# Two graph-attention layers on eight cores: the second graph's layer-0 inverses by ScalarE's logarithm and exponential

## The chip, the cores and the metric

The kernel runs on the 8 cores of one Trainium2 chip. Each core takes two of the 16 graphs and works alone; there is no exchange between cores. The metric is the device time of the slowest core in microseconds (us). A core's engines are TensorE (PE), VectorE (DVE), ScalarE (ACT), GpSimd (POOL) and SyncE (SP, which only issues DMAs).

## What is computed

Per graph, 512 nodes with 256 features and a 512x512 adjacency matrix of zeros and ones. Layer 0 has one head, layer 1 has eight.

```python
# layer 0
q = x @ Wq + bq;  k = x @ Wk + bk
scores = where(adj == 0, -1e18, q k^T / 16)
attn = where(adj == 0, 0, softmax(scores))
x = layer_norm(x + (attn @ x) @ Wc)
# layer 1, eight heads of 32
logits = q k^T / sqrt(32) + log(clip(adj, 1e-8))
x = layer_norm(x + softmax(logits) @ v @ Wo.T + bo)
```

## The kernel before

The nodes of a graph are four tiles of 128 (T = 4). For layer 0 the kernel multiplies x by the context weights ahead (`U`, with a column of ones in front), takes exponentials of the scores, turns them, and in `context0(g, t)` (TensorE, L660 to L667) multiplies the weights of tile t by `U`: eight matmuls of 257 columns (four products, each counted twice by the profile) into one of four PSUM banks called misc. Column 0 of the bank is the softmax denominator, the other 256 the unnormalised context.

VectorE's `context0(g, t)` empties the bank. L1101 limits the denominator from below by 1e-30 into `den0`, L1103 takes the reciprocal into `rden0`, L1105 multiplies the context by it and adds the input rows into X, which is what frees the bank, and L1109 takes the statistics for the layer norm. `front_step[g]` is a semaphore that counts two steps per tile, one for each of `den0` and `rden0`:

```python
dve.tensor_scalar(den0[g][:, t:t + 1], bank[:, 0:1], TINY, None, ALU.max).then_inc(front_step[g], 1)
dve.wait_ge(front_step[g], 2 * t + 1)
dve.reciprocal(rden0[g][:, t:t + 1], den0[g][:, t:t + 1]).then_inc(front_step[g], 1)
dve.wait_ge(front_step[g], 2 * t + 2)
```

After the four tiles come `stats0` (L1115) and on GpSimd one over the standard deviation, then `norm0` (L1120).

The order of all work is written out by hand in the table ORDER. Each engine walks it and takes the steps for which it has a function; an engine's own instructions are in that order, and only semaphores tie the engines together. The second graph's layer 0 is woven into the first graph's layer 1. Around the change the table reads as follows (g first; `max1` is a 32-deep matmul of one head's scores, L710, whose row maxima VectorE takes, L1126):

```python
(1, 'exp0', 3), (0, 'max1', 0, 2), (0, 'max1', 0, 3), (0, 'max1', 0, 4), (1, 'context0', 0),
(0, 'log'), (0, 'max1', 0, 5), (0, 'max1', 0, 6), (0, 'max1', 0, 7), (1, 'context0', 1), (0, 'max1', 0, 8),
(0, 'max1', 0, 9), (0, 'seed1', 0, 0), (0, 'k1', 1), (1, 'turn0', 2), (1, 'turn0', 3), (0, 'max1', 0, 10),
```

then the maxima 11 to 13, `context0(1, 2)`, the maxima 14 and 15, `context0(1, 3)`, `stats0(1)`, `mrow1(0, 0)` (L716, the 16 maxima transposed for the first four heads), `q1(0, 1)` and so on. The misc banks are given out in a ring in this same order, so that a step waits for the drain of the fourth step before it. `log` is ScalarE's logarithm of two tiles of ADJ (L943), `seed1` its copy of them into the score banks (L957), ahead of the layer-1 score matmuls (L746). `k1` and `q1` project the keys and queries of layer 1 (L612); ScalarE writes the high part, K1H or Q1H (L856), VectorE the low part, K1L or Q1L (L1068). From K1L, GpSimd issues the DMAs that stack the keys (L476); from Q1L, SP those of the queries. L912 and L913 are ScalarE's transposed rows XNH and X, L936 its exponentials PR of layer 1.

Of the kernel before, what the change touches and what calls it, by code (L numbers as in the profile page):

```python
# [15 lines left out]
ALU = mybir.AluOpType  # L16
ACT = mybir.ActivationFunctionType
# [3 lines left out]
P = 128  # L21
# [10 lines left out]
TINY = 1e-30  # L32
# [75 lines left out]
    "q1": "dve", "k1": "dve", "v": "act", "max1": "dve", "mrow1": "dve", "project": "dve",  # L108
}

DRAINED_AT = {"score0": "exp0"}

SPLIT = ("q0", "q1", "k1")
# [2 lines left out]
class MiscBanks:  # L116


    def __init__(self, order):
# [17 lines left out]
        for s in self.uses:  # L137
            fills += s[1] != "scores1"
            self.fills[s] = fills
        for s in sorted((s for s in self.uses if s[1] != "scores1"), key=lambda s: place[(s[0], DRAINED_AT.get(s[1], s[1])) + s[2:]]):  # L140
            e = MISC_DRAIN[s[1]]
# [29 lines left out]
def two_layer_graph_attention(nc, x, x_t, adj_t, wq0_t, wk0_t, wq0, wk0, wc0, wq1_t, wk1_t,  # L171
# [24 lines left out]
    with ExitStack() as ctx:  # L196
        def sb(name, shape, dt=F32):
            return ctx.enter_context(nc.sbuf_tensor(name, shape, dt))
# [4 lines left out]
        def sem(name):  # L203
            return ctx.enter_context(nc.semaphore(name))

        def sb_each(name, shape, dt=F32):
            return [sb(f"{name}_{g}", shape, dt) for g in range(B)]

        def sem_each(name):
            return [sem(f"{name}_{g}") for g in range(B)]  # L210
# [5 lines left out]
        ones_r = sb("ones_r", [P, P], F32R)  # L216
        minus_half = sb("minus_half", [P, T])
        eps = sb("eps", [P, T])
        scratch = sb("scratch", [P, 1])


# [49 lines left out]
        den0, rden0 = sb_each("den0", [P, T]), sb_each("rden0", [P, T])  # L271
# [43 lines left out]
        consts_set = sem("consts_set")  # L315
# [23 lines left out]
        front_step = sem_each("front_step")  # L339
# [39 lines left out]

        FOLDED_LOADS, REST_LOADS = 2, 4  # L380
        FILLERS, MORE_FILLERS = 9, 1
        CONSTS = 8
        POOL_SPLITS = (1,)
        block = ctx.enter_context(nc.Block())

# [6 lines left out]
        def misc_bank(*step):  # L392
            return MISC[misc.bank(step)]

        def wait_filled(eng, *step):

            eng.wait_ge(misc_filled, misc.filled(step))

        def wait_drained(eng, *step):

            engine, count = misc.emptied(step)
            eng.wait_ge(misc_drained[engine], count)
# [132 lines left out]
        def _(pe):  # L535
# [8 lines left out]
            def keep_busy(times):  # L544

                for _ in range(times):
                    pe.matmul(ST[0][:], masked_bf[:], bank_cover[:], start=True, stop=True)  # L547
# [12 lines left out]
            def times_bias(n, weights, bias):  # L560
                for c in range(C):
                    for e in range(C):
                        mm = pe.matmul(BIASES0[:, C * n + c:C * n + c + 1], weights[:, e, P * c:P * (c + 1)],
                                       cols[:, bias, e:e + 1], start=(e == 0), stop=(e == C - 1))
                return mm

            times_bias(0, WKT, BQ0).then_inc(biases_multiplied, 1)
            pe.wait_ge(consts_set, CONSTS)
            keep_busy(MORE_FILLERS)
# [262 lines left out]
        def _(act):  # L832
# [51 lines left out]
            def context_rows(g, t):  # L884
                wait_filled(act, g, "u", t)
                act.copy(U[g][:, t, 1:1 + D + 2], misc_bank(g, "u", t)[:, 0:D + 2]).then_inc(misc_drained["act"], 1)

            def floor(g):

                wait_drained(act, g, "u", T - 1)  # L890
                act.activation(bounds0[g][:, :, FLOOR], U[g][:, :, 1 + D], ACT.Identity,
                               bias=floor_bias[:, 0:1]).then_inc(floor0_ready[g], 1)
# [100 lines left out]
            def part_high_output(g, t):  # L993
                act.wait_ge(part_normalised, t + 1)
                act.copy(OTH[g][:, GROUPS - 1, quarter(t)], sums_v[:, quarter(t)]).then_inc(part_high, 1)

            follow({
                "prepare": prepare, "split": split, "q0": q0, "u": context_rows, "floor": floor,
                "exp0": exp0, "turn0": weights_turned, "transpose": rows_transposed, "q1": q1, "k1": k1, "v": values, "scores1": exp1,
                "log": log_adjacency, "seed1": seed1,  # L1000
                "inverse": inverse, "high_output": high_output,
                "part": part_high_output, "stats1": rstd1_of_pair,
# [4 lines left out]
        def _(dve):  # L1007
# [3 lines left out]
                dve.memset(part[:, :, D + 1:D + 2].bitcast(F32), 0.0).then_inc(consts_set, 1)  # L1011
            dve.memset(minus_half[:], -0.5).then_inc(consts_set, 1)
            dve.memset(eps[:], LN_EPS).then_inc(consts_set, 1)
            for g in range(B):
                dve.memset(U[g][:, :, 0:1], 1.0).then_inc(consts_set, 1)
            dve.memset(bank_cover[:], 0.0).then_inc(bank_cover_set, 1)
            dve.wait_ge(consts_set, CONSTS)
            dve.wait_ge(ident_ready, 1)
# [76 lines left out]
            def context0(g, t):  # L1095

                bank = misc_bank(g, "context0", t)
                wait_filled(dve, g, "context0", t)
                if t == 0:
                    dve.wait_ge(x_loaded[g], DMA)  # L1100
                dve.tensor_scalar(den0[g][:, t:t + 1], bank[:, 0:1], TINY, None, ALU.max).then_inc(front_step[g], 1)  # L1101
                dve.wait_ge(front_step[g], 2 * t + 1)
                dve.reciprocal(rden0[g][:, t:t + 1], den0[g][:, t:t + 1]).then_inc(front_step[g], 1)  # L1103
                dve.wait_ge(front_step[g], 2 * t + 2)
                dve.scalar_tensor_tensor(out=X[g][:, t, :], in0=bank[:, 1:D + 1], scalar=rden0[g][:, t:t + 1],  # L1105
                                         in1=X[g][:, t, :], op0=ALU.mult, op1=ALU.add)\
                   .then_inc(misc_drained["dve"], 1)
                wait_drained(dve, g, "context0", t)
                dve.bn_stats(st0[g][:, t, :], X[g][:, t, :]).then_inc(stats_step[g], 1)  # L1109
# [88 lines left out]
            def finish(g, t):  # L1198
# [6 lines left out]
                "prepare": prepare, "split": split, "clip": clip, "bias": bias,  # L1205
                "q0": lambda g, c: lo(g, "q0", c, Q0L[g], Q0H[g], key_bias[:, c, :]),
                "score0": score0, "context0": context0, "stats0": stats0, "norm0": norm0,
                "transpose": rows_low,
                "q1": lambda g, c: lo(g, "q1", c, Q1L, Q1H, cols[:, BQ1, c:c + 1]),
# [8 lines left out]
        def _(pool):  # L1218
# [3 lines left out]
                               pattern=[[-1, P]], channel_multiplier=1).then_inc(ident_ready, 1)  # L1222
            pool.wait_ge(consts_set, CONSTS)

# [106 lines left out]
```

## Time and profile before

| | |
|---|---|
| median of 3 runs | 159.95 us (159.45 to 160.04) |
| the profiled execution | 159.55 us, of which span of its slowest core 157.7 us |
| spans of the eight cores | 156.3 to 157.7 us |
| busy: TensorE, VectorE, ScalarE, GpSimd | 93%, 68%, 60%, 48% of the span |
| mean granted clock of TensorE | 0.990 on the slowest core, 0.996 to 0.999 on the others |

The profile is of one execution, on the slowest of the cores (core 5). The span goes from the first to the last instruction. The chain of waits is followed back from the last instruction: at each step to what released it, or to the instruction before it on its engine. "Idle before" is the time for which an engine stood still before an instruction, with what released it behind the arrow.

### The profile page before, as it was taken

What the parts mean: (1) busy time and instruction counts of PE and PEld (TensorE: products, weight loads), DVE (VectorE), ACT (ScalarE), POOL (GpSimd) and SP (SyncE); (2) the same over time, 40 slices, a digit from 0 to 9 for tenths busy, and PEclk for the clock granted to TensorE, in tenths of its full rate; (3) what the DMA queues carried; (4) which work ended last, traced back from release to release, by engine and by line L of the source; (5) the groups of instructions that cost most, each with busy time, mean ns of one, the idle gap of its engine ahead of it and who ended that gap; (6) DMA issues with size and microseconds to landing.
All of it is one profiled execution on the core that took longest, in us unless ns stands there. A gap on an engine that the chain in (4) does not pass through costs nothing.

```text
span 157.7 us, 2647 instructions; the slowest of 8 cores (156.3 to 157.7 us)
## 1 busy us (share of the span) xinstructions
PE 146.7 (93%) x932; PEld 93.4 (59%) x932; DVE 107.0 (68%) x239; ACT 95.1 (60%) x184; POOL 75.2 (48%) x86
## 2 busy tenths in 40 slices
PE   5999998999999789999899999999999999999970
PEld 1688877889878456677656354333333434958550
DVE  2164453479956989978697947629878590876973
ACT  3054436705884804028765596989699988958330
POOL 1000400963000952950004979999999400397930
PEclk9999999999999999999999999999999999999996
DMA  5799895000002650522435611425300000001032
GB/s 140 218 306 321 230 343 144 2 0 4 4 0 58 182 161 0 133 69 70 101 89 130 185 38 34 101 67 118 90 0 0 2 0 6 0 4 63 3 116 86
DMA packets 10045, 14.27 MB, mean 90 GB/s; under 512 B 2096, under 2 KB 6064, under 8 KB 10032
## 3 DMA queue, kind: packets, MB, share of 16 engines
q1 hardware_dynamic: 8496, 10.96, 24.1%
q0 software_dynamic: 1536, 3.15, 8.0%
q8 instruction: 7, 0.11, 0.3%
q14 instruction: 6, 0.05, 0.1%
HBM read 6.69 MB, written 1.05 MB: 49 GB/s over the span
## 4 chain that ended last, share of the span: by engine, by line
PE 82%; DVE 7%; ACT 6%; issue 2%; DVEq 0%; POOL 0%; POOLq 0%; ACTq 0%
PE misc L612 11%; PE misc L665 8%; PE misc L645 7%; PE scores L746 7%; PE values L781 7%; PE denominators L781 7%; PE misc L710 5%; PE misc L631 4%; PE scores L547 3%; PE misc L807 3%; PE scores L741 3%; PE denominators L772 2%; PE values L772 2%; PE misc L746 2%; PE misc L698 2%; PE values L555 2%
## 5 line engine op out<-in xcount | busy, mean ns | idle before, releaser
L1126 DVE TENSOR_REDUCE mx<-misc 128x1 f32<-128x512 f32 x64 | 40.0, 682 | 5.2 <-PE misc L710 5.1
L476 POOL DMA_DIRECT2D KS<-K1H x32 | 16.1, 506 | 32.0 <-DVE K1L L1068 32.0
L1270 POOL TENSOR_TENSOR PR<-PR,ADJ 128x1024 f32<-128x1024 f32 x9 | 21.2, 2383 | 14.4 <-ACT PR L925 13.5
L936 ACT ACTIVATE PR<-scores 128x512 f32<-128x512 f32 x36 | 19.6, 598 | 6.3 <-PE scores L746 6.3
L665 PE MATMUL misc<-U,P 128*128 128x257 f32 x64 | 15.0, 385 | 0.8 <-DVE X L1105 0.6
L710 PE MATMUL misc<-K1H,Q1H 32*128 32x512 f32 x64 | 13.7, 495 | 1.7 <-ACT ROWS L898 0.8
L1239 POOL TENSOR_TENSOR XTL<-P,XTH 128x512 fp32r<-128x512 f32 x2 | 3.2, 1624 | 23.8 <-ACT XTH L852 23.8
L665 PEld LDWEIGHTS misc<-U,P 128*128 128x128 f32 x64 | 11.7, 189 | 3.4 <-issue 1.9
L746 PE MATMUL scores<-QS,KS 97*128 97x512 f32 x36 | 13.6, 451 | 0.0
L957 ACT ACTIVATE scores<-ADJ 128x512 f32<-128x512 f32 x24 | 13.5, 610 | 0.1
L1139 DVE TENSOR_TENSOR PR<-PR,ADJ 128x1024 f32<-128x1024 f32 x7 | 8.9, 1305 | 5.5 <-ACT PR L925 4.4
L781 PE MATMUL denominators<-PR,ones 128*32 128x512 f32 x96 | 12.3, 601 | 0.0
L710 PEld LDWEIGHTS misc<-K1H,Q1H 32*128 32x128 f32 x64 | 5.6, 181 | 11.1 <-DVE mx L1126 4.4
L781 PE MATMUL values<-PR,V 128*32 128x512 f32 x96 | 12.1, 598 | 0.0
L746 PEld LDWEIGHTS scores<-QS,KS 97*128 97x128 f32 x36 | 5.8, 187 | 10.4 <-ACT scores L957 5.1
L898 ACT ACTIVATE ROWS<-misc,nm 128x512 f32<-128x512 f32 x8 | 5.4, 686 | 5.9 <-DVE nm L1092 3.7
L1088 DVE TENSOR_REDUCE bounds<-misc 128x1 f32<-128x512 f32 x8 | 5.5, 688 | 4.5 <-PE misc L648 4.4
L925 ACT ACTIVATE PR<-scores 128x512 f32<-128x512 f32 x14 | 7.6, 596 | 1.6 <-PE scores L741 1.6
L856 ACT ACTIVATE Q0H<-misc,biases 128x512 fp32r<-128x512 f32 x4 | 2.8, 692 | 9.1 <-PE misc L612 9.1
L476 POOL DMA_DIRECT2D KS<-K1L x16 | 8.0, 497 | 0.0
L856 ACT ACTIVATE Q1H<-misc,cols 128x512 fp32r<-128x512 f32 x4 | 2.7, 686 | 8.6 <-PE misc L612 8.6
L856 ACT ACTIVATE K1H<-misc,cols 128x512 fp32r<-128x512 f32 x4 | 2.8, 689 | 7.0 <-PE misc L612 7.0
(178 smaller groups left out, 330.4 us busy)
## 6 DMA issues: line engine op xcount, KB each, us to landing
ADJ<-adj_t SPq DMA_DIRECT2D x2, 1024.0 KB, 12.2
QS<-Q1H SPq DMA_DIRECT2D x32, 64.0 KB, 2.0
KS<-K1H POOLq DMA_DIRECT2D x32, 64.0 KB, 2.0
P<-x_t SPq DMA_DIRECT2D x4, 256.0 KB, 7.4
X<-x SPq DMA_DIRECT2D x2, 512.0 KB, 13.0
QS<-Q1L SPq DMA_DIRECT2D x16, 64.0 KB, 2.0
KS<-K1L POOLq DMA_DIRECT2D x16, 64.0 KB, 2.0
out<-X SPq DMA_DIRECT2D x4, 256.0 KB, 2.3
```

The source lines that it names most:

```text
L476: queue.dma_start(stack[row:row + DK, PER_GROUP * group + h, :].bitcast(F32), src[part, group, :].bitcast(F32)).then_inc(loaded[g][group], ...
L612: mm = pe.matmul(bank[:], w[:, k, P * c:P * (c + 1)], s[:, k, :], start=(n == 0), stop=(n == len(terms) - 1))
L645: pe.matmul(bank[:], qq[g][:, c, quarter(t)], kk[g][:, c, :], start=(n == 0), stop=False)
L665: mm = pe.matmul(bank[:, 0:D + 1], P0[g][:, k, quarter(t)], U[g][:, k, 0:D + 1], start=(k == 0), stop=(k == T - 1))
L710: pe.matmul(bank[:], Q1H[part, group, quarter(t)], K1H[part, group, :], start=True, stop=True).then_inc(misc_filled, 1)
L746: pe.matmul(bank[:], KS[g][:, h, quarter(k)], QS[g][:, h, :], start=not is_seeded(quad), stop=True, skip_group_check=True).then_inc(scores ...
L781: mm = pe.matmul(bank[DK * h:DK * (h + 1), :], w, PR[quad % WEIGHT_BUFFERS][:, h, :], start=(k == 0), stop=(k == T - 1))
L936: act.activation(PR[quad % WEIGHT_BUFFERS][:, h, :], score_bank(g, quad, pair, n)[:], ACT.Exp, scale=SCALE1).then_inc(exp_done, 1)
L957: act.activation(ST[n][:], ADJ[g][:, k, :], ACT.Copy, scale=SEED).then_inc(seeded, 1)
L1126: dve.tensor_reduce(mx1[g][:, group, h, t:t + 1], misc_bank(g, "max1", group, n)[:], AX.X, ALU.max, negate=True).then_inc(misc_drained["dv ...
L1139: dve.tensor_tensor(w, w, clipped, ALU.mult).then_inc(masked_dve, 1)
L1270: pool.tensor_tensor(w, w, clipped, ALU.mult).then_inc(masked_pool, 1)
```

## The change

For the graphs in `INVERSE0_BY_ACT`, the second one only, ScalarE gets a step for `context0`: it waits for the bank, writes the logarithm of denominator + 1e-30 into `den0`, waits for that by the same semaphore, and writes exp(-that) into `rden0`. VectorE leaves out the limit and the reciprocal and waits for both steps of ScalarE before it makes X. The first graph is done as before. The constant 1e-30 becomes a 128x1 tile, set by VectorE at the start.

```diff
+INVERSE0_BY_ACT = (1,)
...
+        tiny = sb("tiny", [P, 1])
...
-        CONSTS = 8
+        CONSTS = 9
...
+            def context_inverse(g, t):
+                if g in INVERSE0_BY_ACT:
+                    wait_filled(act, g, "context0", t)
+                    act.activation(den0[g][:, t:t + 1], misc_bank(g, "context0", t)[:, 0:1], ACT.Ln,
+                                   bias=tiny[:, 0:1]).then_inc(front_step[g], 1)
+                    act.wait_ge(front_step[g], 2 * t + 1)
+                    act.activation(rden0[g][:, t:t + 1], den0[g][:, t:t + 1], ACT.Exp, scale=-1.0).then_inc(front_step[g], 1)
...
+            dve.memset(tiny[:], TINY).then_inc(consts_set, 1)
...
-                dve.tensor_scalar(den0[g][:, t:t + 1], bank[:, 0:1], TINY, None, ALU.max).then_inc(front_step[g], 1)
-                dve.wait_ge(front_step[g], 2 * t + 1)
-                dve.reciprocal(rden0[g][:, t:t + 1], den0[g][:, t:t + 1]).then_inc(front_step[g], 1)
+                if g not in INVERSE0_BY_ACT:
+                    dve.tensor_scalar(den0[g][:, t:t + 1], bank[:, 0:1], TINY, None, ALU.max).then_inc(front_step[g], 1)
+                    dve.wait_ge(front_step[g], 2 * t + 1)
+                    dve.reciprocal(rden0[g][:, t:t + 1], den0[g][:, t:t + 1]).then_inc(front_step[g], 1)
                 dve.wait_ge(front_step[g], 2 * t + 2)
```

The instructions of ScalarE from the last exponential of the second graph's layer-0 scores to Q1H, before (P_1 is the turned weights, ADJ the adjacency tiles of the first graph):

```order
L898 ACTIVATE ROWS_1_62<-misc,nm_1 128x512
L943 ACTIVATE ADJ<-ADJ 128x512 x2
L957 ACTIVATE scores<-ADJ 128x512 x2
L856 ACTIVATE K1H<-misc,cols 128x512
L903 COPY P_1_58<-misc 128x4x128 x2
L856 ACTIVATE Q1H<-misc,cols 128x512
```

And the same stretch of ScalarE with the change, from the first logarithm of a denominator to the last exponential:

```order
L895 ACTIVATE den_1<-misc,tiny 128x1
L898 ACTIVATE rden_1<-den_1 128x1
L955 ACTIVATE ADJ<-ADJ 128x512 x2
L895 ACTIVATE den_1<-misc,tiny 128x1
L898 ACTIVATE rden_1<-den_1 128x1
L969 ACTIVATE scores<-ADJ 128x512 x2
L860 ACTIVATE K1H<-misc,cols 128x512
L915 COPY P_1_58<-misc 128x4x128 x2
L895 ACTIVATE den_1<-misc,tiny 128x1
L898 ACTIVATE rden_1<-den_1 128x1
L895 ACTIVATE den_1<-misc,tiny 128x1
L898 ACTIVATE rden_1<-den_1 128x1
```

The logarithms of ADJ now stand behind the pair of tile 0, the seeds behind that of tile 1, and the pairs of tiles 2 and 3 stand between the turned weights and Q1H.

VectorE around tiles 0 and 1 of the second graph, before (mx_0 are the first graph's maxima):

```order
L1126 TENSOR_REDUCE mx_0<-misc 128x1 x5
L1101 TENSOR_SCALAR den_1<-misc 128x1
L1103 RECIPROCAL rden_1<-den_1 128x1
L1105 SCALAR_TENSOR_TENSOR X<-misc,rden_1,X 128x256
L1109 BN_STATS st_1<-X 128x6
L1126 TENSOR_REDUCE mx_0<-misc 128x1 x3
```

And with the change:

```order
L1140 TENSOR_REDUCE mx_0<-misc 128x1 x5
L1119 SCALAR_TENSOR_TENSOR X<-misc,rden_1,X 128x256
L1123 BN_STATS st_1<-X 128x6
L1140 TENSOR_REDUCE mx_0<-misc 128x1 x3
L1119 SCALAR_TENSOR_TENSOR X<-misc,rden_1,X 128x256
```

The two small instructions are gone from each tile; nothing else on VectorE changes places.

## Rows read from the trace of the kernel before

**Rows 1.** The page: header, busy times, shares of the chain by engine

```profile
span 157.7 us, 2647 instructions; the slowest of 8 cores (156.3 to 157.7 us)
...
PE 146.7 (93%) x932; PEld 93.4 (59%) x932; DVE 107.0 (68%) x239; ACT 95.1 (60%) x184; POOL 75.2 (48%) x86
...
PE 82%; DVE 7%; ACT 6%; issue 2%; DVEq 0%; POOL 0%; POOLq 0%; ACTq 0%
```

**Rows 2.** The chain in order of time: start us, us, what; from 53 us

```profile
53.43 1.99 PE misc L665 x8
55.42 0.02 issue
55.45 0.17 DVE den L1101
...
55.84 0.49 DVE X L1105
...
56.47 1.97 PE misc L665 x8
...
60.51 0.70 ACT K1H L856
...
61.23 0.76 DVE K1L L1068
...
64.74 0.17 DVE den L1101
...
65.13 0.49 DVE X L1105
...
67.32 0.39 PE misc L716 x2
...
71.89 1.09 ACT PR L936 x2
```

**Rows 3.** Timeline, 55 to 71 us: start, us, engine, what, idle before

```profile
55.45 0.16 DVE L1101 TENSOR_SCALAR den<-misc 128x1 f32<-128x1 f32 x1 [0.23 <-PE misc L665]
...
58.49 0.15 DVE L1101 TENSOR_SCALAR den<-misc 128x1 f32<-128x1 f32 x1
...
61.23 0.75 DVE L1068 SCALAR_TENSOR_TENSOR K1L<-misc,cols,K1H 128x512 fp32r<-128x512 f32 x1 [0.23 <-ACT K1H L856]
...
64.74 0.16 DVE L1101 TENSOR_SCALAR den<-misc 128x1 f32<-128x1 f32 x1 [0.28 <-PE misc L665]
...
65.06 2.00 PE L665 MATMUL misc<-U,P 128*128 128x257 f32 x8
...
67.18 0.15 DVE L1101 TENSOR_SCALAR den<-misc 128x1 f32<-128x1 f32 x1
...
70.06 0.75 DVE L1068 SCALAR_TENSOR_TENSOR Q1L<-misc,cols,Q1H 128x512 fp32r<-128x512 f32 x1 [0.98 <-ACT Q1H L856]
```

**Rows 4.** Timeline, ScalarE, 52 to 70 us

```profile
52.65 1.14 ACT L943 ACTIVATE ADJ<-ADJ 128x512 f32<-128x512 f32 x2
53.88 1.12 ACT L957 ACTIVATE scores<-ADJ 128x512 f32<-128x512 f32 x2
60.51 0.69 ACT L856 ACTIVATE K1H<-misc,cols 128x512 fp32r<-128x512 f32 x1 [5.51 <-PE misc L612]
...
69.34 0.69 ACT L856 ACTIVATE Q1H<-misc,cols 128x512 fp32r<-128x512 f32 x1 [7.18 <-PE misc L612]
```

**Rows 5.** Timeline, ScalarE, 146 us: logarithm and exponential on two columns

```profile
146.85 0.29 ACT L989 ACTIVATE ve<-mv,eps 128x2 f32<-128x2 f32 x1 [0.20 <-DVE mv L1185]
147.18 0.20 ACT L991 ACTIVATE rstd<-ve 128x2 f32<-128x2 f32 x1
```

**Rows 6.** Groups of ScalarE by form: busy us, mean ns of one

```profile
L881 ACT COPY V<-misc 128x512 f32<-128x512 f32 x4 | 2.4, 594 | 2.7 <-PE misc L698 2.7
L943 ACT ACTIVATE ADJ<-ADJ 128x512 f32<-128x512 f32 x4 | 2.3, 630 | 0.0
...
L967 ACT ACTIVATE sums_w<-denominators 128x256 f32<-128x256 f32 x1 | 0.4, 385 | 2.6 <-PE denominators L772 2.6
```

**Rows 7.** Timeline, the start of the kernel

```profile
1.13 0.06 DVE L1013 MEMSET eps<- 128x4 f32 x1
...
1.19 0.29 POOL L1221 TENSOR_SCALAR_AFFINE_SELECT ident<-ident 128x128 f32<-128x128 f32 x1 [0.24 <-POOL ident L1219]
```

**Rows 8.** Windows, TensorE: stretch, us, busy (x), granted clock, DMA share, GB/s

```profile
52.00:54.00 2.00, 1.07 (x6) 1.00 0.65 158
...
154.00:157.70 3.70, 0.00 (x0) 0.58 0.22 76
```

More of the change, by code:

```diff
@@ L998, in _ @@
                 "prepare": prepare, "split": split, "q0": q0, "u": context_rows, "floor": floor,
-                "exp0": exp0, "turn0": weights_turned, "transpose": rows_transposed, "q1": q1, "k1": k1, "v": values, "scores1": exp1,
+                "exp0": exp0, "turn0": weights_turned, "context0": context_inverse, "transpose": rows_transposed, "q1": q1, "k1": k1, "v": values, "scores1": exp1,
                 "log": log_adjacency, "seed1": seed1,
```

## The prediction

> **What bounds the kernel now.** I read the page's header and chain shares first. The span is 157.7 us, TensorE is busy 93% of it and carries 82% of the chain that ended last; VectorE carries 7%, ScalarE 6% [rows 1]. So an edit on VectorE and ScalarE counts only where one of them stands between two matmuls. Next I read the chain in order of time over the stretch that the change touches, the second graph's layer-0 context, 53 to 68 us [rows 2]. `context0(1, 0)` ends on TensorE at 55.42, and the chain leaves TensorE for VectorE there: den at 55.45, then the reciprocal, X at 55.84; the matmuls of `context0(1, 1)` start at 56.47 because they want the bank that X emptied. The same happens after `context0(1, 2)`: den at 64.74, X at 65.13, bn_stats, two maxima, and at 67.32 the transposition of the maxima (L716), which waits for the last of them. After `context0(1, 1)` the chain stays on TensorE, goes to ScalarE's K1H at 60.51 and VectorE's K1L at 61.23. `context0(1, 3)` is not in the chain.
>
> Then VectorE's timeline in the same stretch, for its idle time [rows 3]. Before den it idles 0.23 us at tile 0 and 0.28 us at tile 2, both released by TensorE. At tiles 1 and 3 it comes with no idle time shown, but only just: den starts at 58.49, and the matmuls from 56.47 for 1.97 [rows 2] end at 58.44; at tile 3 den starts at 67.18 and the matmuls end at 65.06 + 2.00 = 67.06 [rows 3]. In none of the four does VectorE come late enough for work done elsewhere to be waiting for it; at most 0.12 us late. That decides my forecast. Last, ScalarE's timeline [rows 4]: it makes two logarithms of ADJ and two seeds from 52.65 to 55.00, then idles 5.51 us until K1H at 60.51.
>
> **The part on VectorE that goes.** For each of four tiles a limit and a reciprocal: from the start of den to the start of X, 55.84 - 55.45 = 0.39 us, and 65.13 - 64.74 = 0.39 [rows 2]. Removed in all: 4 x 0.39 = 1.56 us of VectorE's time.
>
> **The part on ScalarE that comes.** For each tile Ln with a bias pointer on a 128x1 column in PSUM, a wait for its own semaphore, Exp on 128x1 in SBUF; then VectorE's X starts. The nearest rows are the same two functions on two columns at the end of the kernel (L989, L991): Ln at 146.85, Exp at 147.18, so 0.33 from start to start, and the Exp takes 0.20 [rows 5]. A handover from one engine to another costs 0.02 to 0.03 in the chain, as from the end of TensorE at 55.42 to den at 55.45 [rows 2]. From the start of Ln to the start of X: 0.33 + 0.20 + 0.03 = 0.56 us. Ln starts as soon after TensorE as den did, so each tile gets 0.56 - 0.39 = 0.17 us later, if nothing covers it. Nothing in the profile shows Ln on one column of PSUM. From below: a 128x512 copy out of PSUM takes 594 ns where Ln out of SBUF takes 630 [rows 6], so the source may save 0.04 and leave +0.13. From above: Ln of 128x256 out of PSUM takes 385 ns [rows 6], with 0.03 behind it 0.42 instead of 0.33, and +0.26 per tile. I take 0.17, since L989 is nearest in size and has the same bias.
>
> [...]
>
> **Which of the four are on the path.**
> Tile 0: on it. VectorE waited for TensorE, and TensorE's next matmuls waited for X. +0.17.
> Tile 1: hidden. Ln starts at 58.44 + 0.03, X at 59.03, where before it came at 58.49 + 0.39 = 58.88: 0.15 later than the rest. But VectorE idles 0.23 us before K1L [rows 3], which waits for ScalarE's K1H. 0.08 is left; without that cover another 0.15 would be on the path.
> Tile 2: on it, like tile 0. +0.17.
> Tile 3: relative to before, TensorE's matmuls are shifted by tile 0 alone and end at 67.23, so X starts at 67.23 + 0.03 + 0.56 = 67.82, against 67.18 + 0.39 = 67.57 before: 0.25 late, where VectorE's queue is already 0.34 late. Nothing is added, and what follows runs into the 0.98 us for which VectorE idles before Q1L [rows 3]. 0.
>
> **What stands behind the new waits on ScalarE.** Its queue is in order, so the two logarithms of ADJ now stand behind tile 0's Exp (from 52.65 moved to 56.0, ending at 57.2), and the two seeds behind tile 1's, from 59.2 to 60.3. The next in the queue is K1H, which could start at 60.51 + 0.17 = 60.68 as its matmuls end. Nearly 0.4 us is left; if that cover were gone, each 0.1 us that a seed ends late would move K1H and K1L, both in the chain, by 0.1. The readers of the seeds are the score matmuls, which come before ScalarE's PR at 71.89 [rows 2], so they don't mind. The copies of the turned weights come before tile 2's Ln in the queue; Q1H, at 69.34 + 0.34, comes 1.9 us after tile 3's Exp. GpSimd's stacking of keys and SP's of queries wait for K1L and Q1L, and move with them.
>
> **Memset of the constant.** One more 128x1 memset on VectorE at 1.13 us; such a one takes 0.06, but the next ones start 0.01 later each, and GpSimd's identity, which the first matmuls wait for, ends at 1.19 + 0.30 = 1.49 [rows 7]. 0.01 at most, taken as 0.
>
> **Sum.** 2 x 0.17 = +0.34 us by 68 us. From there on the chain is TensorE's, with every later step behind the L716 matmul and projection L612 that it moved, so I expect it to reach the end. The profiled execution took 159.55 us (span 157.7 and 1.85 around it), so 159.89 against its own time. The median of the runs shown is 159.95, 0.40 above that, so 160.29: 0.2% slower, say 160.3. A measurement of this kernel can tell about 0.5% from no change, 0.8 us; this lies inside.
>
> **The rivals.**
> *VectorE is relieved.* If VectorE bound this stretch, the four times 0.39 us would come off: 159.95 - 1.56 = 158.4. For it: VectorE is the second busiest engine with 68% [rows 1] and stands in the chain between these matmuls. Against it: the idle times of 0.23 and 0.28 us with TensorE as releaser, and at most 0.12 us of lateness at the other two [rows 3]; Ln and Exp take 0.53, so VectorE would have to come 0.56 us after the matmuls for never waiting. [...] Here the rows show it waiting just where the work is moved.
> *All four exposed.* The cover of 0.23 us before K1L or that before Q1L fails, or Ln from PSUM takes its upper bound. 4 x 0.17 = 0.68 to 4 x 0.26 = 1.04: 160.6 to 161.0. It is slower by over 0.5% from 0.20 us per tile. For it: the margin at tile 1 is only 0.08. Against it: tile 3 is followed by an idle 0.98.
> *It costs nothing.* Ln may start before den could, or a delay may be made up by TensorE later, in a place where it waits for a DMA that didn't move: 159.95.
> [...]
>
> **How the numbers follow.** Forecast 0.64; all four exposed 0.14, of which 0.05 from 0.20 us per tile on; nothing 0.10; relief 0.07; clock 0.05. So faster by over 0.5%: 0.07. Slower by over 0.5%: 0.05 + 0.05 = 0.10. Within: 0.83. The range: the forecast with its bounds is 159.95 + 0.26 to + 0.52, so 160.2 to 160.5; the costless case reaches down to 159.95 and the runs shown of one kernel lie between 159.45 and 160.04, which takes it to 159.4; all four exposed reaches 161.0, with the scatter 161.1. Left out: relief and clock, 0.12.
>
> **What would show it.** In the changed profile: Ln to X 0.5 to 0.6 us at each tile; VectorE idle before X for 0.23 + 0.56 = 0.8 us at tile 0 and 0.28 + 0.56 = 0.8 at tile 2, released by ScalarE's rden; den of tile 0 in ScalarE followed by the ADJ logarithms, K1H with idle time before it still, released by TensorE; the idle before K1L shrunk from 0.23 to under 0.1; from the start of `context0(1, 0)` to L716 14.23 us instead of 67.32 - 53.43 = 13.89; the granted clock at 1.00 throughout. I would be wrong if X starts less than 0.39 us after the matmuls, if K1H waits for nothing (the seeds late), if the distance from `context0(1, 0)` to L716 grows by over 0.6 us or shrinks, or if the time moves by over 0.5 us where that distance doesn't.

## The result, and the profile after

The changed kernel took 160.24 us, median of 20 runs, against 159.79 of the kernel before, 20 runs alternating with it: ratio 1.0031, 95% interval 1.0019 to 1.0044. That is 0.50 us slower (0.30 to 0.70), or 0.45 by the medians. It lies inside the half per cent that the prediction took as the limit between no change and a change, but clear of zero.

The header and the chain shares of the changed kernel's page, against [rows 1]: VectorE is less busy by 1.1 us, ScalarE busier by 1.7, and both have a percent more of the chain.

```profile
span 158.5 us, 2651 instructions; the slowest of 8 cores (156.5 to 158.5 us)
...
PE 146.5 (92%) x932; PEld 93.3 (59%) x932; DVE 105.9 (67%) x232; ACT 96.8 (61%) x192; POOL 75.2 (47%) x86
...
PE 81%; DVE 8%; ACT 7%; issue 2%; DVEq 0%; ACTq 0%
```

Its chain in order of time (start us, us, what), which answers to [rows 2]; DVEq is VectorE's sequencer. Lines have moved: L669 are the matmuls of `context0`, L895 Ln, L898 Exp, L1119 X, L720 the transposed maxima.

```profile
53.22 1.99 PE misc L669 x8
55.21 0.02 issue
55.23 0.27 ACT den L895
55.50 0.02 issue
55.53 0.21 ACT rden L898
55.74 0.03 issue
55.77 0.05 DVEq L1118
55.81 0.04 issue
55.86 0.49 DVE X L1119
...
56.49 1.99 PE misc L669 x8
...
58.50 0.27 ACT den L895
...
58.79 0.21 ACT rden L898
...
59.10 0.50 DVE X L1119
...
61.24 0.76 DVE K1L L1081
...
64.75 0.27 ACT den L895
...
65.34 0.50 DVE X L1119
...
67.53 0.39 PE misc L720 x2
```

The reader sees Ln and Exp stand in the chain at tiles 0 and 2 where the limit and the reciprocal stood, and at tile 1 too, where the chain had stayed on TensorE before. Whether tile 1 costs time can't be read from that: a path that is only as long as the one it replaces adds nothing, and e2 below shows that this is the case. From the start of Ln to X it is 0.63 us at tile 0 and 0.59 at tile 2, against 0.39 at both. New in the chain is VectorE between Exp and X: an entry of its sequencer, and another 0.04.

VectorE's timeline in the same profile, against [rows 3]:

```profile
55.86 0.48 DVE L1119 SCALAR_TENSOR_TENSOR X<-misc,rden,X 128x256 f32<-128x256 f32 x1 [0.83 <-ACT rden L898]
...
59.10 0.48 DVE L1119 SCALAR_TENSOR_TENSOR X<-misc,rden,X 128x256 f32<-128x256 f32 x1 [0.51 <-ACT rden L898]
...
61.24 0.75 DVE L1081 SCALAR_TENSOR_TENSOR K1L<-misc,cols,K1H 128x512 fp32r<-128x512 f32 x1
...
65.34 0.48 DVE L1119 SCALAR_TENSOR_TENSOR X<-misc,rden,X 128x256 f32<-128x256 f32 x1 [0.88 <-ACT rden L898]
...
67.71 0.48 DVE L1119 SCALAR_TENSOR_TENSOR X<-misc,rden,X 128x256 f32<-128x256 f32 x1 [0.23 <-ACT rden L898]
...
70.27 0.75 DVE L1081 SCALAR_TENSOR_TENSOR Q1L<-misc,cols,Q1H 128x512 fp32r<-128x512 f32 x1 [1.04 <-ACT Q1H L860]
```

VectorE waits for ScalarE at every tile, 2.45 us in all, where it had waited 0.51 for TensorE: the 1.56 us that it was to gain turned into waiting, and more. Before K1L no idle time is left of the 0.23; before Q1L it is 1.04 instead of 0.98. ScalarE's timeline, against [rows 4], shows that what stands behind its waits is done in time: the seeds (L969) start at 58.90, and K1H still comes after 0.51 us of idleness.

```profile
55.23 0.26 ACT L895 ACTIVATE den<-misc,tiny 128x1 f32<-128x1 f32 x1 [2.68 <-PE misc L669]
55.53 0.20 ACT L898 ACTIVATE rden<-den 128x1 f32<-128x1 f32 x1
55.64 1.13 ACT L955 ACTIVATE ADJ<-ADJ 128x512 f32<-128x512 f32 x2
...
58.90 1.10 ACT L969 ACTIVATE scores<-ADJ 128x512 f32<-128x512 f32 x2
60.52 0.69 ACT L860 ACTIVATE K1H<-misc,cols 128x512 fp32r<-128x512 f32 x1 [0.51 <-PE misc L616]
```

Half a microsecond is near the scatter of single runs, so the experiments are also read on a distance inside the trace, called **the stretch** below: in the chain, from the start of the matmuls of `context0(1, 0)` to the transposition of the first group's maxima. Before it is 67.32 - 53.43 = 13.89 us on the slowest core and 13.87 to 13.89 on all eight; with the change 67.53 - 53.22 = 14.31, and 14.31 to 14.33 on all eight. What lies ahead, from the first graph's `context0` to the second's, is 25.73 to 25.80 before and 25.74 to 25.80 after; from the maxima to the last entry of the chain it is 87.19 to 87.26 before and 87.17 to 87.26 after. So the whole difference of 0.44 us arises in the stretch, nothing is made up behind it, and it agrees with the 0.45 of the medians.

### The profile page after: what moved, and what is told of

Its sections match the earlier page's. It is cut to its first block, busy times and chain, and to the rows that moved or that the text cites. A ratio compares the mean times of both kernels' runs of the same rounds, so it can differ in the third digit from the quotient of the medians.

```text
span 158.5 us, 2651 instructions; the slowest of 8 cores (156.5 to 158.5 us)
## 1 busy us (share of the span) xinstructions
PE 146.5 (92%) x932; PEld 93.3 (59%) x932; DVE 105.9 (67%) x232; ACT 96.8 (61%) x192; POOL 75.2 (47%) x86
## 4 chain that ended last, share of the span: by engine, by line
PE 81%; DVE 8%; ACT 7%; issue 2%; DVEq 0%; ACTq 0%
PE misc L616 10%; PE misc L669 8%; PE misc L649 7%; PE scores L750 7%; PE values L785 7%; PE denominators L785 7%; PE misc L714 5%; PE misc L635 4%; PE scores L551 3%; PE misc L811 3%; PE scores L745 3%; PE denominators L776 2%; DVE mx L1140 2%; PE values L776 2%; PE misc L750 2%; PE misc L702 2%
## 5 line engine op out<-in xcount | busy, mean ns | idle before, releaser
L669 PE MATMUL misc<-U,P 128*128 128x257 f32 x64 | 15.0, 385 | 1.0 <-DVE X L1119 0.9
L669 PEld LDWEIGHTS misc<-U,P 128*128 128x128 f32 x64 | 11.7, 189 | 3.6 <-issue 2.1
L969 ACT ACTIVATE scores<-ADJ 128x512 f32<-128x512 f32 x24 | 13.5, 609 | 0.0
L649 PE MATMUL misc<-XTH,Q0H 128*128 128x512 f32 x16 | 6.8, 423 | 0.0
L1081 DVE SCALAR_TENSOR_TENSOR Q1L<-misc,cols,Q1H 128x512 fp32r<-128x512 f32 x4 | 3.0, 751 | 5.2 <-ACT Q1H L860 5.2
```

What stands on the lines that cost most here:

```text
L649: pe.matmul(bank[:], qq[g][:, c, quarter(t)], kk[g][:, c, :], start=(n == 0), stop=False)
L669: mm = pe.matmul(bank[:, 0:D + 1], P0[g][:, k, quarter(t)], U[g][:, k, 0:D + 1], start=(k == 0), stop=(k == T - 1))
L969: act.activation(ST[n][:], ADJ[g][:, k, :], ACT.Copy, scale=SEED).then_inc(seeded, 1)
```

## The experiments

Each was timed with the kernel before on the same chip. "Stretch" is read on all eight cores (on some cores of e2, e5 and e11 the chain takes another branch near the maxima, and core 0 of e11, with a span of 163.9 us, is left out; the rest are given).

| | stretch us | median us (kernel before) | ratio, 95% interval |
|---|---|---|---|
| before | 13.87 to 13.89 | 159.79 | |
| the change | 14.31 to 14.33 | 160.24 (159.79) | 1.0031, 1.0019 to 1.0044 |
| e1, one wait fewer | 14.21 to 14.24 | 159.92 (159.74) | 1.0027, 1.0002 to 1.0052 |
| e2, tiles 1 and 3 | 13.86 to 13.88 | 159.78 (159.74) | 1.0011, 0.9995 to 1.0027 |
| e3, tiles 0 and 2 | 14.30 to 14.33 | 160.28 (159.74) | 1.0056, 1.0037 to 1.0074 |
| e4, no inverse | 13.21 to 13.23 | 159.07 (159.74) | 0.9956, 0.9936 to 0.9975 |
| e5, both | 13.86 to 13.88 | 159.82 (159.71) | 1.0001, 0.9981 to 1.0021 |
| e9, one wait only | 14.14 to 14.16 | 159.98 (159.71) | 1.0024, 1.0006 to 1.0042 |
| e10, third step | 14.94 to 14.97 | 160.85 (159.71) | 1.0071, 1.0048 to 1.0093 |
| e8, row sums, ScalarE | 13.21 to 13.23 | 159.03 (159.71) | 0.9962, 0.9945 to 0.9978 |
| e11, first graph | 13.86 to 13.89 | 159.59 (159.65) | 0.9992, 0.9968 to 1.0015 |
| e12, row sums, VectorE | see below | 159.24 (159.65) | 0.9976, 0.9963 to 0.9988 |

### Which tiles are on the path: e2 and e3

The two are one edit with another tuple; each maker counts its own tiles on a semaphore of its own.

```diff
-                if g in INVERSE0_BY_ACT:
+                if g == 1 and t in ACT_TILES:      # (1, 3) in e2, (0, 2) in e3
```

> ScalarE makes the inverse of tiles 1 and 3 of the second graph only; tiles 0 and 2 as before. Theory (only tiles 0 and 2 are on the path): the distance from context0(1, 0) to the transposed maxima stays at 13.88 to 13.90, K1L comes with almost no idle time before it, the time is within 0.1 us of the kernel before. Rival (each of the four adds its quarter of the 0.43): distance 14.1, time +0.2. Rival (the late logarithms and seeds on ScalarE are the cost): the seeds are still behind tile 1's pair, so about the whole +0.43 stays.

> ScalarE makes the inverse of tiles 0 and 2 only. Theory: the distance is 14.30, the whole +0.42, the time +0.4 us against the kernel before, like the full change. Rival (each of the four adds a quarter): 14.1, +0.2.

The stretch is unchanged in e2 and has the whole +0.44 in e3. Equal shares per tile are out, and so is the late seed, since in e2 the seeds are as late as in the change. Tile 1's cover shows on VectorE's timeline in e2: X comes at 59.02 after 0.51 us of waiting, K1L follows with no idle time in front, and the next context isn't moved. The time of e3 is a little above what its trace shows (the lower end of its ratio, 1.0037, is 0.59 us, against 0.44); it has 6 runs, and the medians give 0.54. What the difference is stays open.

```profile
59.02 0.48 DVE L1124 SCALAR_TENSOR_TENSOR X<-misc,rden,X 128x256 f32<-128x256 f32 x1 [0.51 <-ACT rden L900]
...
61.16 0.75 DVE L1083 SCALAR_TENSOR_TENSOR K1L<-misc,cols,K1H 128x512 fp32r<-128x512 f32 x1
```

### How far the cover reaches: e10

```diff
+                    act.copy(between[:, t:t + 1], den0[g][:, t:t + 1]).then_inc(between_step, 1)
+                    act.wait_ge(between_step, t + 1)
-                    act.activation(rden0[g][:, t:t + 1], den0[g][:, t:t + 1], ACT.Exp, scale=-1.0)
+                    act.activation(rden0[g][:, t:t + 1], between[:, t:t + 1], ACT.Exp, scale=-1.0)
```

> The changed kernel with a copy of the 128x1 column on ScalarE between Ln and Exp, so each tile's inverse comes 0.20 + 0.03 = 0.23 us later. Theory (tile 1's cover of 0.23 us before K1L is used up by the change, tile 3's is not): tiles 0, 1 and 2 pay, distance 14.32 + 0.69 = 15.01, time 1.1 us above the kernel before; tile 3 pays nothing. Rival (tile 1 is not on the path at all): 14.32 + 0.46 = 14.78.

14.95: three tiles pay 0.20 to 0.23 each, where two would have given 14.78. Tile 1 is covered up to the change's delay and no further: the chain runs from X through VectorE to K1L without a break, as in the change and not in [rows 2], and here it is the longer way by 0.20.

```profile
59.67 0.49 DVE X L1123
...
60.19 0.43 DVE st L1127
60.62 1.19 DVE mx L1144 x2
61.81 0.67 DVE K1L L1085
```

### What the removed instructions cost: e4

```diff
-                dve.tensor_scalar(den0[g][:, t:t + 1], bank[:, 0:1], TINY, None, ALU.max)
-                dve.reciprocal(rden0[g][:, t:t + 1], den0[g][:, t:t + 1])
+                inverse = ones[:, 0:1]     # g == 1; the first graph as before
```

> Leaves out the inverse of the second graph's denominators altogether: its layer-0 context is added unnormalised (a column of ones takes the place of the inverse). It measures what VectorE's two small instructions cost. Theory: 0.39 us at tiles 0 and 2, where VectorE waits for the matmuls, and nothing at tiles 1 and 3: distance 13.88 - 0.78 = 13.1, time -0.8 us against the kernel before. Rival (VectorE bounds the stretch, so all four count): distance 12.3, time -1.5. Rival (something else takes over, such as the release of an earlier bank): less than -0.5.

13.22: 0.66 less, not 0.78. Tile 0 gives its 0.39. At tile 2 TensorE takes over as the bound after 0.27, for the third context runs into the fourth without VectorE between them in the chain:

```profile
62.32 1.97 PE misc L665 x8
64.30 0.43 PE misc L710 x2
64.73 1.93 PE misc L665 x8
66.66 0.32 PE misc L716 x2
```

So 1.56 us of removed VectorE work is worth 0.66 us of time at the very most, even if nothing takes its place; the time of e4 (-0.70 us by the ratio, -1.02 to -0.40) says the same.

### What stands behind the waits on ScalarE: e5

```diff
-                    act.activation(den0[g][:, t:t + 1], misc_bank(g, "context0", t)[:, 0:1], ACT.Ln, ...)
+                    act.activation(aside[:, t:t + 1], U[g][:, t, 0:1], ACT.Ln, ...)
-                if g not in INVERSE0_BY_ACT:
+                if True:
```

> VectorE keeps its limit and reciprocal for the second graph, and ScalarE does its Ln and Exp besides, at the same places of its queue and behind the same wait for the matmuls, on a column of ones in SBUF and into tiles that nobody reads. Only what stands behind the waits on ScalarE differs from the kernel before (the logarithms of ADJ, the seeds). Theory (this costs nothing, the seeds end 0.5 us before K1H's matmuls): distance 13.88, time +0.0. Rival (part of the 0.43 is ScalarE's queue): above 13.95, time +0.1 or more.

The stretch stays at 13.87 and the ratio is 1.0001. The logarithms of ADJ and the seeds, 3 and 5 us late, cost nothing.

### The handover: e1 and e9

```diff
-                wait_filled(dve, g, "context0", t)
-                if t == 0:
-                    dve.wait_ge(x_loaded[g], DMA)
+                if g not in INVERSE0_BY_ACT:
+                    wait_filled(dve, g, "context0", t)
+                    if t == 0:
+                        dve.wait_ge(x_loaded[g], DMA)
```

This is e9, where the wait for the second graph's rows stands in `stats0(0)` instead; e1 moves only `wait_filled`.

> The changed kernel, but for the second graph VectorE doesn't wait for the matmuls itself any more, only for ScalarE's exponential, which comes after them. Measure: from the start of context0(1, 0) to the transposition of the maxima, 13.88 us before and 14.32 with the change on the eight cores. Theory (the handover from Exp to X took 0.10 instead of 0.03 because X has two semaphores to wait for, one of them in an instruction of its own): Exp to X back to about 0.03, Ln to X 0.53 instead of 0.60, the distance 14.18, the time 0.14 us under the changed kernel, 0.3 above the kernel before. Rival (the 0.10 is what a ScalarE result takes to reach VectorE here): Ln to X stays at 0.60, the distance at 14.32.

> As e1, and the wait for the second graph's input rows is taken 25 us earlier on VectorE, so that X waits for ScalarE's exponential alone at tile 0 too. Theory (every further semaphore that X waits for costs 0.03 to 0.07 in the chain): Exp to X 0.03 at tile 0 instead of 0.09, the distance 14.22 - 0.06 = 14.16, the time 0.28 above the kernel before. Rival (tile 0's 0.09 is something else): 14.22.

In the program as built, X of the change carries these waits at tile 0, and in e9 one of them:

```
L1119 SCALAR_TENSOR_TENSOR X<-misc,rden_1,X 128x256 [waits front_step_1,x_loaded_1,misc_filled]
L1120 SCALAR_TENSOR_TENSOR X<-misc,rden_1,X 128x256 [waits front_step_1]
```

In the trace of the change, X at tile 0 itself waits for `misc_filled` alone, the first of its three waits in the source. The waits for `front_step` and `x_loaded` stand in an instruction of VectorE's sequencer ahead of it, the DVEq L1118 of the chain, at 55.77 and 50 ns long; at the other three tiles the one there waits for `front_step` alone and takes 21 ns. L1118 is the line of the wait for `front_step`, which the exponential raises.

The chain of e9 has no entry of VectorE's sequencer between Exp and X, and the handover is 0.02 to 0.03 us again:

```profile
55.39 0.27 ACT den L895
55.66 0.02 issue
55.68 0.21 ACT rden L898
55.90 0.02 issue
55.92 0.49 DVE X L1120
```

From the change to e9 the stretch falls from 14.32 to 14.15, by 0.17, through waits that had all been met earlier than the last one, that for the matmuls by half a microsecond. e1 takes 0.10 of it (0.14 was expected: at its tile 0 the wait for the rows goes with X, that for the exponential stands ahead of it in an instruction of the sequencer, L1119 at 55.99, 21 ns long, and X starts 0.09 after Exp). The times of e1 and e9 alone couldn't tell this; their intervals overlap that of the change.

### Where the swap costs nothing: e11

```diff
-INVERSE0_BY_ACT = (1,)
+INVERSE0_BY_ACT = (0,)
```

> The change applied to the first graph instead of the second. There VectorE waits for TensorE before tiles 1 to 3 as well (0.19, 0.40, 0.40 us), but TensorE goes on with other work that doesn't need the banks back at once: the chain stays on TensorE from 27.65 to 41.17. Theory (the later X costs only where TensorE waits for it): from the first graph's context0 to the second's 25.77 us as before, the time within 0.1 us of the kernel before. Rival (the cost is in the number of small instructions or handovers, wherever they are): +0.4 us as in the second graph.

From the first graph's context to the second's it is 25.78 to 25.84 us on the seven cores read, against 25.73 to 25.80 before: 0.03 more in the mean, and the ratio's interval is on both sides of 1. In the chain of core 5 TensorE doesn't wait for VectorE: the 32 matmul records of L669 run from 27.53 for 6.94 us, as those of L665 did before, 6.94 us from 27.65. VectorE waits for ScalarE there too:

```profile
33.37 0.48 DVE L1119 SCALAR_TENSOR_TENSOR X<-misc,rden,X 128x256 f32<-128x256 f32 x1 [0.49 <-ACT rden L898]
...
35.10 0.48 DVE L1119 SCALAR_TENSOR_TENSOR X<-misc,rden,X 128x256 f32<-128x256 f32 x1 [0.79 <-ACT rden L898]
```

### The inverse off the path: e8 and e12

The denominator of a row is also the sum of its exponentials, which ScalarE can have in hand two microseconds and more before the matmuls are done.

```diff
+                summed = dict(accum_out=sums0[g][:, t:t + 1]) if g in INVERSE0_BY_ACT else {}
                 act.activation(ROWS0[g][:, t % 2, :], misc_bank(g, "score0", t)[:], ACT.Exp,
-                               bias=nm0[g][:, t:t + 1], scale=SCALE0).then_inc(misc_drained["act"], 1)
+                               bias=nm0[g][:, t:t + 1], scale=SCALE0, **summed).then_inc(misc_drained["act"], 1)
+                if summed and t == T - 1:
+                    wait_drained(act, g, "score0", t)
+                    act.activation(den0[g][:], sums0[g][:], ACT.Ln, bias=tiny[:, 0:1]).then_inc(front_step[g], 1)
+                    act.wait_ge(front_step[g], 1)
+                    act.activation(rden0[g][:], den0[g][:], ACT.Exp, scale=-1.0).then_inc(front_step[g], 1)
```

> For the second graph ScalarE sums each row of the layer-0 weights while it makes the exponentials (accumulated output, tile by tile), and takes one Ln and one Exp of all four sums right after the last exponential, in the time in which it idles; VectorE multiplies by that and has no small instruction left. Theory (the cost is the place on the path, not the engine): distance 13.22 as without the inverse, so -0.66 against the kernel before and -1.10 against the change; what is not known is the price of the accumulated output on the four exponentials, which are in the chain before context0 at 51.8 and some more: 0 to 0.3 us each. Time -0.66 to +0.2 us against the kernel before. Rival (ScalarE's result is late whatever its place): 14.0 or more.

> As e8, but the one inverse of all four row sums is VectorE's limit and reciprocal on 128x4, ahead of context0(1, 0) in its queue, instead of ScalarE's Ln and Exp. Theory (ScalarE idles at that place and VectorE does not): VectorE comes 0.39 us later, has 0.22 of idle time there, so tile 0 pays 0.17 to 0.19 and the others nothing: distance 13.40 against e8's 13.22, time 0.2 above e8, -0.4 against the kernel before. Rival (the engine makes no difference once the inverse is ahead): 13.22.

e8's stretch is 13.22, that of e4, which makes no inverse at all. ScalarE has the four inverses ready at 53.18, two microseconds before the first matmul result; each accumulated output is an instruction of 0.20 us:

```profile
51.82 0.70 ACT L907 ACTIVATE ROWS<-misc,nm 128x512 f32<-128x512 f32 x1
52.40 0.21 ACT L907 ACTIVATION_READ_ACCUMULATOR ROWS<-misc,nm 128x1 f32 x1
52.64 0.30 ACT L911 ACTIVATE den<-sums,tiny 128x4 f32<-128x4 f32 x1
52.97 0.21 ACT L913 ACTIVATE rden<-den 128x4 f32<-128x4 f32 x1
...
64.08 0.48 DVE L1124 SCALAR_TENSOR_TENSOR X<-misc,rden,X 128x256 f32<-128x256 f32 x1 [0.28 <-PE misc L670]
```

The price is ahead of the stretch: from the first graph's context to the second's 25.83 to 25.88 us, some 0.08 more than before, since only the last of the four reads stands in the chain, and most of it lies beside the exponential's end. In sum 0.66 - 0.08 = 0.58 us gained, and 0.61 by the ratio (0.35 to 0.88). It beats both kernels: 0.44 + 0.58 = 1.02 us under the change by the traces.

Its chain at tile 0 also says more of the handover. X has the same three waits there as in the change, two of them again in an instruction of the sequencer (L1123 at 53.28, 50 ns), but now the wait for the matmuls, which goes with X itself, is met last. X starts 0.02 us after the matmuls (0.02 to 0.03 on the eight cores):

```profile
53.19 1.99 PE misc L670 x8
55.18 0.02 issue
55.20 0.49 DVE X L1124
```

In e12 the chain goes through VectorE ahead of tile 0, so the stretch can't be read as above; from the first graph's context to the maxima it takes 39.35 us, against 39.07 in e8 and 39.66 before. The engine does make a difference, 0.28 where 0.18 was expected:

```profile
54.92 0.16 DVE L1110 TENSOR_SCALAR den<-sums 128x4 f32<-128x4 f32 x1
55.11 0.18 DVE L1112 RECIPROCAL rden<-den 128x4 f32<-128x4 f32 x1
55.42 0.48 DVE L1124 SCALAR_TENSOR_TENSOR X<-misc,rden,X 128x256 f32<-128x256 f32 x1
```

From the start of the reciprocal to that of X it is 0.31, not the 0.20 of the kernel before (the reciprocal takes 0.19 on the four columns and 0.17 on one, 0.02 of that): again X has the waits for the matmuls and the rows besides that for its inverse, the inverse comes last, and its wait stands in the sequencer's instruction (L1123 at 55.33, 50 ns). From the reciprocal's end to X it is 0.12, as from Exp to X in the change.

## Why the prediction was right, and where it was off

**The bound.** TensorE's chain with VectorE between two matmuls at tiles 0 and 2, as read from [rows 2, 3]: e2 and e3 show it without remainder. "VectorE is relieved" fell: with 1.56 us of its work gone and nothing put in its place (e4) 0.66 us would have come off, and VectorE waited 2.45 us for ScalarE in the change.

**The sizes of Ln and Exp.** Predicted from [rows 5] as 0.33 from start to start and 0.20. Measured 0.30 (55.23 to 55.53) and 0.20. The source in PSUM saves 0.03, as the lower bound had it: Ln with the same bias takes 262 ns on the PSUM column and 294 on an SBUF column (e5).

**The handover: the step that missed.** The prediction took 0.03 us from Exp to X. The chain has 0.12 at tile 0 (55.74 to 55.86) and about 0.09 at tile 2. e9 shows where it comes from: with the exponential's semaphore as X's only one it is 0.02 to 0.03. What makes the difference is that the wait for the exponential stands in an instruction of the sequencer ahead of X, 50 ns at tile 0 and 21 at tile 2, with 0.03 before it and 0.04 behind it in the chain; with the same waits, but the one on X itself met last, it is 0.02 to 0.03 as well (e8). So each tile on the path cost 0.24 and 0.20 instead of 0.17, and the sum was 0.44 instead of 0.34. It stayed inside the bounds given, +0.13 to +0.26 per tile, but those bounds had been drawn for the Ln. That the time, 160.24, came within 0.05 of the 160.29 worked out is in part luck: the kernel before took 159.79 beside it and not 159.95, which hides the 0.10 that the sum lacked.

**The cover at tile 1.** Predicted: 0.15 of the 0.23 used, 0.08 left. Measured: X comes 0.20 later than the rest, no idle time is shown before K1L, and the chain goes through Ln, Exp and VectorE there. Still nothing is added (from the second context to the third it is 6.26 us before and 6.24 after), and e10 shows that the next 0.2 is paid in full. "All four exposed" was thus closer than it seemed for this tile, by the same handover. Tile 3 never paid, not even in e10.

**ScalarE's queue.** The logarithms and seeds behind the new waits are covered; e5 tests it alone. The margin at K1H was put at nearly 0.4 and is 0.51.

**The rest.** The granted clock stayed at 1.00 from 52 to 60 us, TensorE being busy 1.28 of 2.00 in the first two of them, so a fall of the clock, to which the prediction gave 0.05, is out; what one would have cost no run shows. The extra memset isn't seen: the chain ahead of the stretch is unchanged. The delay did reach the end whole, 87.2 us later.

## What to carry to other kernels

Moving small work from the busier engine (VectorE, 68%) to the idler one (ScalarE, 60%) cost 0.44 us where VectorE waited for TensorE and TensorE for VectorE, and 0.03 where TensorE didn't wait for it (e11). That it would help where the busier engine is late was not shown by any run. Ask at each place who was waiting before the move. ScalarE had to wait for the same matmuls, and there the length of the new chain decided, 0.63 and 0.59 us against 0.39, handovers and all, and not the 1.56 us saved on VectorE's total. The gain was in making the inverse from something that exists earlier: 0.58 us with ScalarE (e8) and 0.3 with VectorE (e12). ScalarE's idleness was of use only there.

## What the runs showed of the hardware that I hadn't expected

In X, where it waited for more than one semaphore, it mattered which one was met last. In the traces of the change, e1, e8 and e12 one wait goes with X itself, the first in the source, and the others stand in an instruction of the sequencer ahead of it, 50 ns long with two of them and 21 with one. When the last one met was among the others, X started 0.12 us after it with two of them there (the change at tile 0, e12) and 0.09 with one (the change at tile 2, e1 at tile 0). When X had that wait alone, or the last one met was the one that goes with X, it started after 0.02 to 0.03 (e9, e8). It isn't the number of waits: X of e8 has the same three at tile 0 as X of the change. In the kernel before, den at tile 0 is the same case as X in e8: of its two waits that for the rows stands in the sequencer's instruction (L1100 at 53.42, 21 ns), that for the matmuls goes with den and is met last, and den starts 0.03 us after them.

Dropping or moving ahead the waits that were met earlier was worth 0.17 us over this stretch (e9). If the first wait in the source went with X there too, putting the wait for the inverse first would, as an estimate from the 0.02 to 0.03 of e8, do as much without dropping any; no run tests that.
